# Offsets aligned as long runs in two halves, and the second layer's normalisation moved into the attention block

## What was changed

The padded copy of the partial offsets becomes flat, with a pitch of 64, so each tap's shift is one run of consecutive elements. What would wrap over the left or right edge is set to zero by two small ScalarE operations per half (`clear_edges`), with a factor per partition from a constant that is loaded. The copies are issued in two halves of 32 image rows, at samples 158 and 222 of a phase in place of 228, and used at samples 172 and 236. Both halves now use one PSUM bank, which VectorE empties twice. `load_rest`, `residual`, `finish` and `store_done` leave the first block. The attention block loads the raw second-layer output and x instead, computes the same in place on its chunk ring, stores x1 from GpSimd's queue, and later reloads it as before. The scale and shift tensors outlive the first block.

```diff
-REST_FROM, REST_STEP = 38, 30
-ALIGN_AT = 228
-POS_AT, POS_STEP = 236, 3
-IDX_AT = (260, 262, 264)
+HALF = H // 2
+ALIGN_AT = (158, 222)
+POS_AT = (172, 175, 178, 181, 236, 239, 242, 245)
+IDX_AT = (186, 256, 258, 260)
...
-            def align(n):
-                sp.wait_ge(s_pev, NCHK * (n + 1))
+            def align(n, half):
+                sp.wait_ge(s_edge, 2 * (2 * n + half + 1))
                 if n:
-                    sp.wait_ge(s_posmm, 2 * n)
+                    sp.wait_ge(s_posmm, 2 * n if half else 2 * n - 1)
                 for k in range(TAPS):
                     rows = slice(NOFF * k, NOFF * k + NOFF)
-                    sp.dma_start(aligned[rows].rearrange("m (y x) -> m y x", x=W),
-                                 part[rows, k // 3:k // 3 + H, k % 3:k % 3 + W]).then_inc(s_aln, 16)
+                    a, e = HALF * W * half, HALF * W * (half + 1)
+                    at = W * (k // 3) + k % 3
+                    sp.dma_start(aligned[rows, a:e], part[rows, at + a:at + e]).then_inc(s_aln[half], 16)
...
+            def clear_edges(n, half):
+                act.wait_ge(s_pev, NCHK * n + (NCHK if half else NCHK // 2 + 1))
+                y0, y1 = ((0, H // 2 + 8), (H // 2 + 8, H))[half]
+                rows = part[:, W + 1:W + 1 + PIX].rearrange("m (y x) -> m y x", x=W)
+                for i, col in enumerate((W - 1, 0)):
+                    cells = rows[:, y0:y1, col]
+                    nc.scalar.activation(cells, cells, ACT.Copy, scale=edge[:, i:i + 1]).then_inc(s_edge, 1)
...
             def positions(n, i):
-                if i == 0:
-                    pe.wait_ge(s_aln, 16 * TAPS * (n + 1))
-                    pe.wait_ge(s_pev, NCHK * (n + 1))
+                if i % 4 == 0:
+                    pe.wait_ge(s_aln[i // 4], 16 * TAPS * (n + 1))
+                    if n or i:
+                        pe.wait_ge(s_pr, 2 * n + i // 4)
...
@@ attention_block, sync: load
+                if n % SPLITS < NCH:
+                    sp.dma_start(xr[:, slot(n), :, :], chunk(raw[B + b])).then_inc(s_x[slot(n)], 16)
+                    if c >= 2:
+                        sp.wait_ge(s_rs, NCH * b + c - 1)
+                    elif b:
+                        sp.wait_ge(s_el, JT * b)
+                    sp.dma_start(xo[:, c % 2, :, :], chunk(x[b])).then_inc(s_xo[c % 2], 16)
+                else:
+                    sp.wait_ge(s_x1[slot(c)], 16 * (NCH // XR * b + c // XR + 1))
+                    sp.dma_start(xr[:, slot(n), :, :], chunk(x1[b])).then_inc(s_x[slot(n)], 16)
@@ scalar: split_x
-                act.wait_ge(s_x[slot(k)], 16 * uses(k))
+                act.wait_ge(s_rs, NCH * b + c + 1)
+                for h in range(CH):
+                    half = xr[:, slot(k), h, :]
+                    ins = nc.scalar.activation(half, half, ACT.Relu, bias=shift[:, B + b, h:h + 1])
+                ins.then_inc(s_fin, 1)
+                act.wait_ge(s_fin, NCH * b + c + 1)
@@ gpsimd, at the start of each image
+                for c in range(NCH):
+                    pool.wait_ge(s_fin, NCH * b + c + 1)
+                    pool.dma_start(x1[b].rearrange("(h p) n -> p h n", p=P)[:, :, CHUNK * c:CHUNK * c + CHUNK],
+                                   xr[:, slot(c), :, :]).then_inc(s_x1[slot(c)], 16)
@@ vector
+            def residual(b, c):
+                k = SPLITS * b + c
+                dve.wait_ge(s_x[slot(k)], 16 * uses(k))
+                dve.wait_ge(s_xo[c % 2], 16 * (NCH // 2 * b + c // 2 + 1))
+                for h in range(CH):
+                    half = xr[:, slot(k), h, :]
+                    ins = nc.vector.scalar_tensor_tensor(out=half, in0=half, scalar=scale[:, B + b, h:h + 1],
+                                                         in1=xo[:, c % 2, h, :], op0=ALU.mult, op1=ALU.add)
+                ins.then_inc(s_rs, 1)
```

More of the change, by code:

```diff
@@ L55, in chunk_at, with deformable_block @@
     return c if r == 0 and 0 <= c < n else None
-def deformable_block(nc, x, wdc, woff, boff, gamma_beta, table, raw, x1, consts):
+def deformable_block(nc, x, wdc, woff, boff, gamma_beta, table, raw, scale, shift, consts):
     PHASES = [(l, b) for l in range(2) for b in range(B)]
@@ L84, in deformable_block @@
         turned = sb("turned", [P, 2, 4, C])
-        partal = sb("partal", [P, CELLS])
+        partal = sb("partal", [P, (H + 2) * W + 2])
+        edge = sb("edge", [NPART, 2])
         pos = sb("pos", [P, NTILE, NPOS])
@@ L97, in deformable_block @@
         kept = sb("kept", [P, 2, CH, GROUP])
-        rest = sb("rest", [P, 2, CH, CHK])
-        done = sb("done", [P, 2, CH, CHK])
         stats = sb("stats", [P, CH, NGROUP, 6])
@@ L104, in deformable_block @@
         small = sb("small", [P, 4, CH])
-        scale = sb("scale", [P, NPH, CH])
-        shift = sb("shift", [P, NPH, CH])
-        part = partal[0:NPART, :].rearrange("m (y x) -> m y x", x=PITCH)
+        part = partal[0:NPART, :]
         aligned = partal[64:64 + NPART, 0:PIX]
@@ L114, in deformable_block @@
         tbank, obank, turnbank, partbank = bank[0:2], bank[2:4], bank[4:6], bank[6]
-        posbank = [bank[6], bank[7]]
-        gnbank = bank[7]
+        posbank = gnbank = bank[7]
         s_const = sem("const_loaded")
@@ L122, in deformable_block @@
         s_tab = [sem(f"table_written{i}") for i in range(2)]
-        s_aln = sem("partials_aligned")
+        s_aln = [sem(f"partials_aligned{i}") for i in range(2)]
         s_gat = [sem(f"patch_gathered{k}") for k in range(PRING)]
         s_raw = [[sem(f"raw_stored{e}{h}") for h in range(CH)] for e in range(2)]
-        s_rl = [sem(f"rest_loaded{i}") for i in range(2)]
-        s_dl = [sem(f"done_loaded{i}") for i in range(2)]
-        s_out = [sem(f"x1_stored{i}") for i in range(2)]
         s_zero = sem("zeroed")
@@ L136, in deformable_block @@
         s_tev = sem("turned_emptied")
+        s_edge = sem("edges_cleared")
         s_posmm = sem("pos_product")
+        s_pr = sem("pos_emptied")
         s_dv = sem("vector_step")
@@ L153, in deformable_block @@
         s_sc = sem("scale_ready")
-        s_res = sem("residual_added")
-        s_fin = sem("image_finished")
-        NCONST = 9
+        NCONST = 10
         block = ctx.enter_context(nc.Block())
@@ L164, in _ @@
             sp.dma_start(sel_hi, consts[0:NPART, 2 * P:2 * P + NPOS]).then_inc(s_const, 16)
+            sp.dma_start(edge[:, :], consts[0:NPART, 2 * P + NPOS + NTILE * NPOS:]).then_inc(s_const, 16)
             sp.dma_start(posbase[:, :, :], consts[:, 2 * P + NPOS:2 * P + NPOS + NTILE * NPOS].rearrange(
@@ L213, in store_kept @@
                              kept[:, g % 2, oh, :]).then_inc(s_raw[g % 2][oh], 16)
[L215 to L235, removed]
             for K in range(XRING - 1):
@@ L252, in _ @@
                 write_table(c)
-            align(0)
+                if c in (NCHK // 2, NCHK - 1):
+                    align(0, c // (NCHK - 1))
             sp.dma_start(wdc_sb[:, :, :, :].rearrange("p h k o -> p h (k o)"),
@@ L275, in _ @@
                             write_table(NCHK * n + c)
[L276 to L284, removed]
+                        if jl in ALIGN_AT:
+                            align(n, ALIGN_AT.index(jl))
             for oh in range(CH):
                 store_kept(NG - 1, oh)
[L287 to L294, removed]
+            for e in range(2):
+                for h in range(CH):
+                    sp.wait_ge(s_raw[e][h], 16 * NG // 2)
         @block.gpsimd
@@ L361, in empty_part @@
                 if n and c == 0:
-                    act.wait_ge(s_aln, 16 * TAPS * n)
+                    for half in range(2):
+                        act.wait_ge(s_aln[half], 16 * TAPS * n)
                 if K == 0:
                     act.wait_ge(s_pz, 1)
-                nc.scalar.activation(part[:, 8 * c + 1:8 * c + 9, 1:W + 1],
-                                     partbank[0:NPART, :].rearrange("m (y x) -> m y x", x=W),
+                nc.scalar.activation(part[:, CHK * c + W + 1:CHK * c + W + 1 + CHK], partbank[0:NPART, :],
                                      ACT.Identity, bias=boff_sb[:, n // B:n // B + 1]).then_inc(s_pev, 1)
+            def clear_edges(n, half):
[5 more added lines that the diff above has]
+                    nc.scalar.activation(cells, cells, ACT.Copy, scale=edge[:, i:i + 1]).then_inc(s_edge, 1)
             def empty_turned(K, i):
@@ L374, in empty_turned @@
                                      turnbank[i][:, :], ACT.Copy).then_inc(s_tev, 1)
[L376 to L382, removed]
             for K in range(NCHK):
@@ L387, in _ @@
                 empty_turned(K, 1)
+                if K in (NCHK // 2, NCHK - 1):
+                    clear_edges(0, K // (NCHK - 1))
             for q in range(NPH):
@@ L408, in _ @@
                             empty_part(NCHK * n + c)
+                            if c in (NCHK // 2, NCHK - 1):
+                                clear_edges(n, c // (NCHK - 1))
                         for i in range(2):
```

(62 more changed lines are left out.)

## The computation

```python
# layer 0
dy1, dx1 = build_offset(conv2d(x, w_tm1, b_tm1), conv2d(x, w_tr1, b_tr1))   # 3x3 convolutions, 6 outputs
out = deform_conv(x, dy1, dx1, w_dc1)          # 9 bilinear samples per pixel, then a product with w
out = relu(group_norm(out, g1, be1, 32))
dy2, dx2 = build_offset(conv2d(out, w_tm2, b_tm2), conv2d(out, w_tr2, b_tr2))
out = deform_conv(out, dy2, dx2, w_dc2)
out = group_norm(out, g2, be2, 32)
x = relu(out + x)                              # x1 in the kernel
# layer 1
theta, phi, g = projections of x (1x1)
attn = softmax(theta^T @ phi, axis=1)          # 2048 x 2048 per image
x = mask_conv(attn @ g) + x
# layers 2 and 3: grouped convolutions with batch norms, a running average over pixels
```

## Baseline

| | before |
|---|---|
| median of three runs | 6672.39 us |
| the profiled execution's own time | 6644.28 us |
| its span | 6642.5 us |
| PE, DVE, ACT, POOL busy | 75%, 74%, 45%, 57% |
| gathers (software queue) | 1224.89 MB, 48.0% of 16 engines' span |
| mean granted TensorE clock | 0.88 of full |

### Profiler output for the unedited kernel

One profiled execution on the slowest core, in us unless ns is written; L12 is line 12 of the kernel. 1 busy time (PEld: TensorE's weight loads), 2 busy tenths in 40 slices (PEclk: granted clock), 3 DMA queues, 4 the chain that ended last, 5 costly groups with the idle time before them and its releaser, 6 DMA issues. The chain is left out here.

```text
span 6642.5 us, 75204 instructions
## 1 busy us (share of the span) xinstructions
PE 4980.7 (75%) x22966; PEld 3682.0 (55%) x22966; DVE 4896.4 (74%) x9409; ACT 2994.3 (45%) x5371; POOL 3781.0 (57%) x2812
## 2 busy tenths in 40 slices
PE   3877878878878868868868885999988985666630
PEld 2766657656656656656656664777776662222210
DVE  2887868868868868767768883765756237999989
ACT  2554544545545535545544552332332333555553
POOL 2776767757767757757767770000001016999863
PEclk6998989989989989888888887999999998999975
DMA  6997998989989989989989993012022113111202
GB/s 219 393 398 281 387 362 318 401 336 345 387 321 365 389 292 368 396 317 347 397 324 344 367 362 120 21 57 77 1 73 76 76 43 87 48 48 51 56 16 88
DMA packets 565091, 1552.66 MB, mean 234 GB/s; under 512 B 82551, under 2 KB 184183, under 8 KB 561163
## 3 DMA queue, kind: packets, MB, share of 16 engines
q0 software_dynamic: 336384, 1224.89, 48.0%
q1 hardware_dynamic: 228363, 323.52, 14.9%
HBM read 1374.96 MB, written 166.16 MB: 232 GB/s over the span
## 5 line engine op out<-in xcount | busy, mean ns | idle before, releaser
L309 POOL DMA_INDIRECT patch<-table,idx x2304 | 2776.3, 1205 | 1188.7 <-DVE blend L554 564.6
L554 DVE SCALAR_TENSOR_TENSOR blend<-patch,wgt,blend 128x256 f32<-128x256 f32 x6912 | 2835.0, 478 | 808.3 <-ACT blend L325 791.7
L450 PE MATMUL bank<-cols,wdc_sb 128*128 128x256 f32 x9216 | 2410.0, 401 | 7.0 <-DMA wdc_sb<-wdc 6.3
L450 PEld LDWEIGHTS bank<-cols,wdc_sb 128*128 128x128 f32 x9216 | 1750.3, 204 | 202.5 <-DMA wdc_sb<-wdc 6.5
L325 ACT ACTIVATE blend<-patch,wgt 128x256 f32<-128x256 f32 x2304 | 1138.9, 506 | 1183.1 <-DMA patch<-table,idx 1148.4
L436 PE MATMUL bank<-ident,blend 128*128 128x128 f32 x4608 | 936.1, 300 | 554.8 <-DVE blend L554 536.8
L436 PEld LDWEIGHTS bank<-ident,blend 128*128 128x128 f32 x4608 | 607.9, 150 | 907.0 <-DVE blend L554 726.6
L334 ACT ACTIVATE cols<-bank 128x512 f32<-128x512 f32 x1152 | 673.5, 585 | 636.2 <-PE bank L436 634.2
L1617 POOL TENSOR_TENSOR acc<-tmpg,acc 128x1024 f32<-128x1024 f32 x320 | 759.2, 2415 | 102.5 <-ACT tmpg L1583 102.4
L1661 DVE SCALAR_TENSOR_TENSOR total<-vslot,total 128x1024 f32 (+1 forms) x672 | 762.1, 1206 | 28.8 <-DMA total<-x 28.3
L1543 PE MATMUL vslot<-yv,wl 128*128 128x512 bf16 x1344 | 428.6, 402 | 192.2 <-DVE total L1661 143.8
(11 more groups left out here) (204 smaller groups left out, 5669.3 us busy)
## 6 DMA issues: line engine op xcount, KB each, us to landing
table<-turned SPq DMA_DIRECT2D x256, 256.0 KB, 10.5
patch<-table,idx POOLq DMA_INDIRECT x2304, 9.2
raw<-kept SPq DMA_DIRECT2D x256, 128.0 KB, 5.8
xr<-x SPq DMA_DIRECT2D x64, 512.0 KB, 4.5
yv<-parts SPq DMA_DIRECT2D x384, 64.0 KB
xin<-x SPq DMA_DIRECT2D x32, 512.0 KB, 9.1
xin<-raw SPq DMA_DIRECT2D x32, 512.0 KB, 9.8
rest<-raw SPq DMA_DIRECT2D x32, 512.0 KB, 9.1
```

The source lines that it names most:

```text
L309: nc.gpsimd.indirect_dma_start(out=patch[:, J % PRING, :], out_offset=None, in_=table[b], in_offset=bass.IndirectOffsetOnAxis(ap=idx[:, q ...
L450: mm = nc.tensor.matmul(obank[oh][:, 0:GROUP].rearrange("p (t n) -> p t n", t=GROUP_TILES), wdc_sb[:, h, k, oh * P:(oh + 1) * P], cols[:, ...
L554: nc.vector.scalar_tensor_tensor(out=acc, in0=patch[:, (J + i) % PRING, corner * C:(corner + 1) * C], scalar=wgt[:, q % 2, jl // TAPS, jl ...
```

## On the chip

The kernel now needs 3.6% less time.

The changed kernel takes 6432.05 us (median of four, 6409.78 to 6452.72) against 6672.83 us: ratio 0.9635, interval 0.9606 to 0.9664. That is 241 us off, where 293 were forecast; 6432 lies at the upper edge of the stated range.

A forecast was written before the change was run, and what follows sets the result against it. The prediction took the gathers to bound the kernel until about 4000 us, except at one stop a phase. Its terms, 230 + 10 + 43 + 20 - 10 = 293 us off 6672.4, gave 6378 us, 8 times in 10 between 6330 and 6435.

The forecast's parts named there:

- the two as 240 and 53 us: Predicted gains of the change's two parts: new alignment alone 240 us, second layer's normalisation moved into the attention block 53 us.
- Seven stops, worth 33 us each, 230 us: Once-a-phase waits for aligning copies, when gathers dry up: long runs asked for earlier nearly remove them, seven times 33 us gained.
- The last three phases rid of the normalisation, 20 us: Last three phases of the first block, a little longer than the others: taking the second layer's work out gives 20 us.
- The passage to the attention block, 43 us: Last image's bare normalisation before the attention block's first product: about 15 us must remain, 43 us gained.
- The start, 10 us: First alignment, ahead of all gathers: gains perhaps 10 us.
- The attention block pays 10 us: Normalisation added to attention chunks: 4.0 us of DVE hidden under PE's 9 us, only starts and latencies lost over four images.
- The 9 us of the prediction: Attention block: PE's estimated pace per chunk, from the fifth chunk's phi coming 45 us after the first product.
- The serial chain of load, residual step, rectifier, store and reload: Attention block's four slots: would pace 32 chunks at 19 us, not 9; 320 us more, about 6700 us; slower had chance 0.02.

## Looking back

### Why the prediction was right, and where its sizes were not

The direction held, and 6432 us lies 3 us inside the range around 6378 (6330 to 6435; the terms, 293 us off 6672.4, give 6379). The main cause of the gain is that two loads came off a stage bound by its gathers: a stop of 34 us in each phase, in which the gathers dried up, and the second layer's normalisation (load, scale, add x, rectify, store) beside the last three phases and bare behind them. With the new alignment alone the kernel took 6522 us, some 140 us less than before (ratio 0.979, 113 to 168 us); with the normalisation moved alone it took 6559 us, some 106 us less (ratio 0.9841, 80 to 132 us); with both, 241 us less. The prediction had the two as 240 and 53 us. Two misses of about 100 and 50 us, of opposite sign, left the total inside the range: that is luck and not the prediction's merit.

**Seven stops, worth 33 us each, 230 us: right for the stop, wrong for the balance.** Before, TensorE waited 34 us in each phase for the copies that align the partial offsets, and the gathers dried up. The waits in the phases are gone. With the copies made for the first phase only, a phase of the first five took 446 us where it took 478 before, so a stop was worth 32 us. The step that failed is the unspoken one that copies made under running gathers are free. The changed kernel's phases take 462 us, 15.7 us more than without copies. In the twelve samples behind each half's issue the time rises from 18 to 25.6 us, and the gathers land after 19.0 and 16.8 us where they had landed after 11.7 and 11.9. Without the copies these places take 17.7 and 17.2 us, and the kernel 6335 us, 97 us less. Before the change TensorE stood still for 34 of the some 39 us in which the copies ran, so there was little to hold up. The gain went, by half, from a wait into contention: 230 us were forecast for the phases, and with the alignment alone all eight together are 122 us shorter.

While the 54 packets of 8 KB of one half are under way, 10.6 us on average, the gathers' own packets of 4 KB take 303 ns (mean of 6000 DMA records) and 81% of them over 200 ns; in the 10 us before each issue they took 163 ns, 0.2% over 200. The gathers move 165 GB/s in that time and the copies 42 GB/s, where 409 GB/s were moved without copies. As an estimate from these figures, some 6 us of gathering are lost at each of the fourteen places, near the 7 us that the kernel loses there. The bytes alone would have cost little: 0.88 MB a phase are 2.3 us at 389 GB/s.

Why packets of 8 KB do this is not settled by these traces, which do not tell DMA engines apart. Each such packet took some 570 ns (median of the trace's DMA records), ahead of the gathers too. One reading comes from the Trainium skill, "DMA: Bandwidth & Descriptors", section "Why a DMA increments its semaphore by 16 and not by 1": a transfer issued from SyncE runs on the largest number of engines, up to 16, that divides the slowest dimension on both its sides, and on the lowest-numbered ones. By that page each copy of 6 partitions would use the same six engines; nine packets of 570 ns on each are, as an estimate, 5.1 us. The trace agrees in that no more than six of the copies' packets are under way at once (seven in one of the sixteen groups), and the measured 7.3 us and 4.9 us of later landing are of that size. It is not the whole of it, though: if the gathers are spread evenly over sixteen engines, six busy ones would hold up 38% of their packets, and 81% were slow. What slowed the others stays open; no run here spread the copies otherwise.

**The last three phases rid of the normalisation, 20 us: far too little.** I took it from their seeming little longer than the others, over stretches that did not begin with the phases. By phase they were 507, 510 and 448 us, and 479, 483 and 410 us with that work moved out and the old stops kept: 93 us. The price was in the profile before:

```profile
rest<-raw SPq DMA_DIRECT2D x32, 512.0 KB, 9.1
done<-x SPq DMA_DIRECT2D x32, 512.0 KB, 12.3
x<-done SPq DMA_DIRECT2D x32, 512.0 KB, 8.4
```

That is 1.5 MB a chunk; eight chunks a phase are 12.6 MB, and at the 370 GB/s that the stage moves they take 34 us, three times 34 being 102 us. With the same transfers and nearly no arithmetic the three phases lost 22 us by the profiles, so it is mainly the traffic; in the last phase alone the arithmetic made about half. The prediction named the gathers' limit at its start and did not use it in this term.

**The passage to the attention block, 43 us: right.** From the last scale of the second layer's normalisation to the first product of the attention block it was 57.8 us and is 12.6 us: 45 us.

**The start, 10 us: right.** The first sample begins 12.4 us earlier; a wait of 12.9 us for the second half's copies is left.

**The attention block pays 10 us: it pays about 50.** I compared VectorE's sum for a chunk, 4.0 us, with TensorE's chunk and called it hidden. The first part holds and the conclusion does not: what counts is where in VectorE's order the residual step (scale and add x, 1.41 us a chunk) stands. It came ahead of theta_lo, the subtraction that makes theta's low part and frees the bank for TensorE's third product, and TensorE waited 1.01 us a chunk in place of 0.29 while VectorE idled 2.99 us a little later. A chunk of the first image takes 6.7 us and took 6.0. The 9 us of the prediction were misread: it is the eighth chunk's phi that came some 45 us after the first product (46.2), the fifth's came after 28.3. With the residual step moved behind theta_lo the first image's seven chunks fall from 46.0 to 42.2 us and the block from 1125 to 1101 us.

More is lost at each of the three passages from one image to the next. From the eighth theta to the next image's first it takes 227 to 229 us and took 220 to 223; then, from the first to the second, 13 us where it took 6 to 8, and 9 to 10 with the new alignment and the old block. VectorE and ScalarE have the residual step and the rectifier of later chunks ahead of the first chunk's theta, and these wait for loads. In the second image the residual step of the third chunk waited until 4064.5 us, and behind it theta_lo of the first:

```profile
PE mbank L762 <- DVE theta_lo L964: 10.9, 1, 10.9
```

TensorE lost 10.9 us at once there (the waits from 4053 to 4078 us), and 9.9 and 11.7 us in the third and fourth image. With the residual step moved these waits are still 5.3 to 9.6 us. The loads of a chunk begin only when the previous image's store has left their ring slot; that part was read from the trace and not isolated. The old block took 1069, 1080 and 1083 us in three profiles and the new one 1125 to 1127 in four, so it pays between 42 and 58 us.

The serial chain of load, residual step, rectifier, store and reload that was named as the way to a slower kernel, 19 us a chunk, did not come: the first image's chunks take 6.7 us.

### What to carry to other kernels

Where one queue of transfers is the limit, price everything that is added or removed there in bytes at the measured rate first, and take copies that are moved under it as load on it, not as hidden work: here removing a wait of 34 us gave 16. Bytes are a floor for that load and not its price: the copies' 2.3 us of bytes a phase cost 15.7 us, since they slowed the gathers' packets. Work added to an engine with idle time is hidden only if no one waits for what stands behind it in that engine's order; put it where the idle time is. And cut a periodic kernel at its own periods before comparing them.

### What the runs showed of the hardware

- Under running gathers nine copies of rows of 256 B kept SyncE's queue for 36 to 44 us, and for 34 to 44 us with half as many rows in each (16 us once). Nine copies of runs of 8 KB kept it 6.4 to 7.1 us. Ahead of the gathers the three took 16.0, 9.0 and 7.0 us. So the price of short rows here was in the time that they held the queue, and gathers in flight raised it; what holds it the traces do not tell.
- The copies' packets of 256 B took 24 ns on average in the trace's DMA records, those of 8 KB 560 ns, 10.9 and 14.6 B/ns. The difference is small beside that in the time of the queue.
- Nine copies of 48 KB each lengthened the landing of gathers from 12 to 19 us for a dozen samples. The DMA share stayed full (1.04) while the rate fell from 409 to 309 GB/s over 25 us, as the gathers' packets of 4 KB took 303 ns in place of 163 while the copies' packets were under way: a full share alone does not say that the gathers move at their best.
